# Attention of layer 0: four score banks and two job banks, with the causal mask added by VectorE

## The chip, the core and the metric

The kernel runs on one core of a Trainium2 chip. The metric is the device time of one execution in microseconds (us). Engines are named TensorE (PE in the rows; PEld are its weight loads), VectorE (DVE), ScalarE (ACT), GpSimd (POOL) and SyncE (SP).

## What is computed

The program is a decoder of two layers for 8 batches of 256 tokens with 256 channels. Its first layer is a long convolution, a causal cross-attention, and a mixture of experts; the second layer has two attentions without mask and experts again. Only the causal cross-attention is touched:

```python
def _L0_xattn_ref(q, k, v, Wq, Wk, Wv, Wo):
    NUM_HEADS = 16; D_K = 256 // NUM_HEADS
    qh = _split_heads(q @ Wq.T); kh = _split_heads(k @ Wk.T); vh = _split_heads(v @ Wv.T)
    scores = einsum('bhqd,bhkd->bhqk', qh, kh) / sqrt(D_K)
    scores = where(tril(ones((S, S))), scores, -inf)
    attn = softmax(scores, axis=-1)
    out = einsum('bhqk,bhkd->bhqd', attn, vh)
    return out.transpose(0, 2, 1, 3).reshape(B, S, 256) @ Wo.T
```

Its result is added to the stream and normalized.

## The kernel before

`twin_attention` makes this attention. A batch has 256 queries and 256 keys, as two tiles of 128 each, and 16 heads. The heads are worked in two halves (`m` is 0 or 1), each of four pairs of heads (`j` is 0 to 3). A pair uses one PSUM bank (512 f32 per partition, 256 for each head), and its matmuls use 32 rows of TensorE's array, other rows for each pair.

A half needs four sets of four banks. Sets s0 and s1 (function `score`) hold the scores of query tile 0 (against 128 keys) and query tile 1 (against 256 keys), with queries on the partitions; VectorE takes each query's negated maximum from them (`maximum`). Sets t0 and t1 (`mirror`) hold the same scores with keys on the partitions; the maxima, turned by matmuls (`turn_maxima`, then ScalarE's `maxima`), are added there by a matmul with ones, ScalarE takes the exponentials, and `gather` multiplies them with the values. Below, s01 is set s1 of half 0, s10 is set s0 of half 1, and so on. The maxima go through GpSimd in between, which splits them in three bf16 pieces in five dependent steps (`split_maxima`).

The causal mask is a matmul of the identity with a constant of 0 and -1e30, added to each bank by TensorE, in the score sets and in the mirror sets.

PSUM has eight banks. Six are for the sets, given out by the table `BANKS`, one row for each of the eight sets of a batch; one is for `gather`; and one, `j_bank`, is for all the small jobs: turning x (`turn_x`), queries and keys (`project_qk`), values (`project_v`), the turned maxima, the turned-back result (`to_tokens`), the turned context (`turn_context`) and the output projection (`tail`). Each of these must wait until the job before it is read out, which costs nothing where other work of TensorE lies between.

The order is written out by hand, for each engine, in a function `body(i, age, last)` that works on batch `i` while it ends the two batches before it: the second half's mirror sets of a batch and its `gather` come in the body of the next batch, and its `tail` in the one after. Each engine's queue is in order, and semaphores tie them together. `bank_free` makes a set wait for the reader of the set that had the bank before: for `max_ready` of VectorE, or for `exp_ready` of ScalarE. SyncE loads `cT` (the context of a batch) when `project_v` of the batch before has ended.

Of the kernel before, what the change touches and what calls it, by code (L numbers as in the profile page):

```python
# [26 lines left out]
P = 128  # L27
# [511 lines left out]
def twin_attention(nc, a, g, tag, w, *, cross, causal, project, scale, load_own=False, prefetch=None):  # L539
# [17 lines left out]
    BANKS = ((0, 1, 2, 3), (4, 5, 0, 1), (2, 3, 4, 5), (0, 1, 2, 3),  # L557
             (4, 5, 0, 1), (2, 3, 4, 5), (0, 1, 2, 3), (0, 1, 4, 5))
# [9 lines left out]
    with ExitStack() as stack:  # L568
# [41 lines left out]
        with nc.Block() as block:  # L610
# [16 lines left out]
            def _(pool):  # L627
# [53 lines left out]
            def _(pe):  # L681
                def turn_x(j):
                    pe.wait_ge(xb_ready, j + STEP)
                    for k in range(KC):
                        for t in range(QT):
                            last = nc.tensor.transpose(j_bank[:, k * S + t * P:k * S + (t + 1) * P],
                                                       xb[:, t, k * P:(k + 1) * P], g.ident[:, :])
                    last.then_inc(xT_ps, STEP)

                def project_qk(j, m):  # L690

# [8 lines left out]
                def project_v(j):  # L700

                    for t in range(QT):
                        for k in range(KC):
                            last = nc.tensor.matmul(j_bank[:, t * D:(t + 1) * D], cT[:, k, t * P:(t + 1) * P],
# [19 lines left out]
                def score(i, m, qt):  # L724
# [5 lines left out]
                    for j in range(PAIRS):  # L730
# [3 lines left out]
                                                alone[rows, m, :, 1, 0:seen], start=True, stop=not causal)  # L734
                        if not causal:
                            last.then_inc(s_ps, 1)
                    if causal:
                        for j in range(PAIRS):
                            nc.tensor.matmul(used[j][:, :, qt * P:(qt + 1) * P], g.ident16[:, :],  # L739
                                             g.causal16[:, :, :], start=False, stop=True).then_inc(s_ps, 1)  # L740

                def turn_maxima(i, m):

                    pe.wait_ge(pieces_ready, i + (m + 1) * HALF)
                    for c in range(2 * QT):
                        last = nc.tensor.matmul(j_bank[:, c * P:(c + 1) * P], pieces[:, c, :], g.ident16[:, :],
                                                start=True, stop=True)
# [40 lines left out]
                def to_tokens(i, m):  # L788

                    pe.wait_ge(raw_ready, i + (m + 1) * HALF)  # L790
                    for qt in range(QT):
                        for t in range(2):
                            c = (qt * 2 + t) * P
                            last = nc.tensor.transpose(j_bank[:, c:c + P],
# [3 lines left out]
                def turn_context(i):  # L798

                    pe.wait_ge(ctx_ready, i + STEP)  # L800
                    for k in range(KC):
                        for t in range(QT):
                            last = nc.tensor.transpose(j_bank[:, k * S + t * P:k * S + (t + 1) * P],
# [3 lines left out]
                def tail(i):  # L807

                    pe.wait_ge(ctxT_ready, i + STEP)
                    for qt in range(QT):  # L810
                        for k in range(KC):
                            last = nc.tensor.matmul(j_bank[:, qt * D:(qt + 1) * D], ctxT[:, k, qt * P:(qt + 1) * P],
# [9 lines left out]
                pe.wait_ge(filled, 2)  # L822

                def body(i, age, last):
                    score(i, 0, 0)
                    if age > 0:
                        if project and age > 1:
                            pe.wait_ge(ctxT_ready, i - STEP)
                        to_tokens(i - STEP, 0)
                        pe.wait_ge(ctx_ready, i - STEP + HALF)  # L830
                        turn_maxima(i - STEP, 1)
                        mirror(i - STEP, 1, 0, (i, 0))
                        if project and age > 1:
                            tail(i - 2 * STEP)
                        mirror(i - STEP, 1, 1, (i, 0))
                    if project and age > 1:
                        pe.wait_ge(norm.summed, i - STEP)
# [4 lines left out]
                    pe.wait_ge(qk_ready, i + STEP)  # L842
                    project_v(i)

                    score(i, 1, 0)
                    pe.wait_ge(v_ready, i + STEP)
                    if age > 0:
                        to_tokens(i - STEP, 1)
                        pe.wait_ge(ctx_ready, i)
                    turn_maxima(i, 0)  # L850
                    mirror(i, 0, 0, (i, 1))
                    if not last:
                        turn_x(i + STEP)
                    mirror(i, 0, 1, (i, 1))
                    if not last:
                        if cross:
                            pe.wait_ge(cT_loaded, i + 2 * STEP)
                        pe.wait_ge(xT_ready, i + 2 * STEP)
                        project_qk(i + STEP, 0)
                    score(i, 1, 1)  # L860
                    gather(i, 0)
                    if project and age > 0:
                        if not last:
                            pe.wait_ge(qk_ready, i + STEP + HALF)
# [3 lines left out]
                if project:  # L868
                    pe.wait_ge(ctxT_ready, last_base)
                to_tokens(last_base, 0)  # L870
                pe.wait_ge(ctx_ready, last_base + HALF)
                turn_maxima(last_base, 1)
                mirror(last_base, 1, 0, (B * STEP, 0))
                if project:
                    tail(last_base - STEP)
                mirror(last_base, 1, 1, (B * STEP, 0))
                gather(last_base, 1)
                if project:
                    pe.wait_ge(norm.summed, last_base)
                to_tokens(last_base, 1)  # L880
                if project:
                    turn_context(last_base)
                    tail(last_base)

            @block.scalar
            def _(act):
# [3 lines left out]
                def queries_keys(j, m):  # L890
                    act.wait_ge(qk_ps, j + (m + 1) * HALF)
# [7 lines left out]
                def maxima(i, m):  # L899
                    act.wait_ge(max_ps, i + (m + 1) * HALF)  # L900
                    wait_reuse(act, t_ps, i + m * HALF)
                    nc.scalar.activation(maxT[:, :, :], fold(j_bank[:, :], 2), ACT.Copy).then_inc(maxT_ready, HALF)
# [38 lines left out]
            def _(dve):  # L941
                def maximum(i, m, qt, j):
                    seen = first_key(qt)
                    dve.wait_ge(s_ps, i + m * HALF + qt * PAIRS + j + 1)
                    if qt == 0 and j == 0:
                        wait_reuse(dve, pieces_ready, i + (m + 1) * HALF - STEP)
                    src = fold(banks[BANKS[m * 4 + ORDER.index(f"s{qt}")][j]][:, :], 2)
                    nc.vector.tensor_reduce(neg_max[:, m, qt:2 * QT:QT, j], src[:, :, 0:seen],  # L948
                                            AX.X, ALU.max, negate=True).then_inc(max_ready, 1)

                def take_x(j):
                    dve.wait_ge(xT_ps, j + STEP)
                    wait_reuse(dve, v_ps, j)
                    nc.vector.tensor_copy(xT[:, :, :], fold(j_bank[:, :], KC)).then_inc(xT_ready, STEP)

                def values(j):
# [3 lines left out]
                                          j_bank[:, :].rearrange("p (t n c) -> p t n c", t=QT, c=DK))\  # L960
# [1884 lines left out]
```

## Time and profile before

| | |
|---|---|
| median of 3 runs | 2184.67 us (2183.85 to 2189.17) |
| profiled execution | 2183.49 us |
| its span | 2181.7 us |
| mean granted TensorE clock over the span | 0.835 |
| TensorE busy over the span | 1591.2 us (73%) |
| VectorE busy | 1385.0 us (63%) |
| ScalarE busy | 799.4 us (37%) |
| GpSimd busy | 679.4 us (31%) |

The span goes from the first to the last instruction; 1.8 us of the execution lie around it. The edited attention takes the part from about 151 to 400 us. In a row of a time line, a number in brackets is the idle time before the instruction, and the arrow says what ended it. Several equal instructions in a row are merged; the second number is then their busy time together. An f32 matmul is recorded as two.

### The profile page before, as it was taken

What the parts mean: (1) busy time and instruction counts of PE and PEld (TensorE: products, weight loads), DVE (VectorE), ACT (ScalarE), POOL (GpSimd) and SP (SyncE); (2) the same over time, 40 slices, a digit from 0 to 9 for tenths busy, and PEclk for the clock granted to TensorE, in tenths of its full rate; (3) what the DMA queues carried; (4) which work ended last, traced back from release to release, by engine and by line L of the source; (5) the groups of instructions that cost most, each with busy time, mean ns of one, the idle gap of its engine ahead of it and who ended that gap; (6) DMA issues with size and microseconds to landing.
All of it is one profiled execution on the core that took longest, in us unless ns stands there. A gap on an engine that the chain in (4) does not pass through costs nothing. (4 is left out here: it accounts for less than half of the span.)

```text
span 2181.7 us, 37723 instructions
## 1 busy us (share of the span) xinstructions
PE 1591.2 (73%) x9274; PEld 1045.4 (48%) x9275; DVE 1385.0 (63%) x4509; ACT 799.4 (37%) x1710; POOL 679.4 (31%) x903
## 2 busy tenths in 40 slices
PE   5979999579999947856565666566554258999990
PEld 4855555446776624433333333333332155666760
DVE  2544444444444435899999999999999443444436
ACT  1214444111111103747575757575765221111110
POOL 1321111023223214234444444444543402323221
PEclk9999999689999965878686868786765578999995
DMA  7400000311111124000000000000020051011103
GB/s 261 149 5 11 10 10 6 117 41 33 32 34 33 30 87 154 6 1 7 1 6 1 6 1 6 1 6 1 6 116 1 0 198 49 31 34 34 31 29 116
DMA packets 57878, 92.69 MB, mean 42 GB/s; under 512 B 5968, under 2 KB 47760, under 8 KB 57232
## 3 DMA queue, kind: packets, MB, share of 16 engines
q1 hardware_dynamic: 40944, 61.70, 8.1%
q0 software_dynamic: 7488, 20.46, 3.0%
q10 hardware_dynamic: 9312, 9.18, 1.4%
q14 instruction: 104, 0.85, 0.1%
q8 instruction: 30, 0.49, 0.1%
HBM read 74.81 MB, written 16.52 MB: 42 GB/s over the span
## 5 line engine op out<-in xcount | busy, mean ns | idle before, releaser
L1453 PE MATMUL c_t<-ident,c_prob 128*128 128x128 f32 x512 | 113.0, 360 | 305.8 <-POOL c_prob L1252 305.7
L1940 DVE MATCH_REPLACE8 w_up<-c_top,w_up 128x256 f32<-128x256 f32 x768 | 308.2, 408 | 1.6 <-issue 1.5
L1252 POOL TENSOR_TENSOR c_prob<-w_up,c_prob 128x512 f32<-128x512 f32 x128 | 162.6, 1270 | 447.6 <-ACT c_prob L1809 447.6
L2441 ACT ACTIVATE e_hid<-e_raw 128x512 f32<-128x512 f32 x156 | 98.3, 630 | 529.7 <-DVE e_raw L2471 529.7
L1936 DVE MAX8 c_top<-w_up 128x8 f32<-128x256 f32 x768 | 286.5, 413 | 3.3 <-DVE c_top L1936 3.2
L2391 PE MATMUL e_u<-w_up,e_xgT 128*128 x624 | 285.6, 601 | 1.9 <-DVE e_xgT L2451 1.4
L2412 PE MATMUL e_yb<-w_down,e_hidT 128*128 x1248 | 282.5, 379 | 1.1 <-DVE e_hidT L2459 1.1
L2412 PEld LDWEIGHTS e_yb<-w_down,e_hidT 128*128 128x128 f32 x1248 | 231.2, 190 | 30.7 <-issue 2.5
L1453 PEld LDWEIGHTS c_t<-ident,c_prob 128*128 128x128 f32 x512 | 72.9, 179 | 349.1 <-POOL c_prob L1252 291.5
L2471 DVE TENSOR_TENSOR e_raw<-e_u,r_bias_up 128x512 f32<-128x512 f32 x156 | 107.9, 692 | 147.3 <-PE e_u L2391 147.3
L1809 ACT ACTIVATE c_prob<-w_up,c_neg_max 128x256 f32<-128x256 f32 x256 | 115.8, 500 | 193.0 <-DVE w_up L1940 192.9
L2391 PEld LDWEIGHTS e_u<-w_up,e_xgT 128*128 128x128 f32 x624 | 114.1, 193 | 117.8 <-issue 117.8
L2479 DVE TENSOR_TENSOR e_y<-e_yb,e_bias_down 128x256 f32<-128x256 f32 x78 | 33.1, 424 | 215.9 <-PE e_yb L2412 215.9
L2355 POOL DMA_INDIRECT ys<-e_y,e_place x78 | 78.0, 1000 | 239.6 <-DVE e_y L2479 239.6
L2345 POOL DMA_INDIRECT e_xg<-x_rows,e_index x78 | 77.6, 995 | 201.5 <-PE e_x L2380 197.0
L1801 ACT ACTIVATE w_up<-w_down,c_neg_max 128x256 f32<-128x256 f32 x256 | 116.1, 500 | 4.6
L1936 DVE MAX8 c_top<-w_down 128x8 f32<-128x256 f32 x256 | 95.4, 414 | 20.1 <-issue 11.1
L948 DVE TENSOR_REDUCE c_neg_max<-c_b 128x2 f32<-128x256 f32 (+1 forms) x128 | 63.6, 551 | 67.3 <-PE c_b L739 66.2
L2459 DVE COPY e_hidT<-e_t 128x512 f32<-128x512 f32 x156 | 100.6, 686 | 4.2 <-PE e_t L2401 1.0
L1940 DVE MATCH_REPLACE8 w_up<-c_top,w_down 128x256 f32<-128x256 f32 x256 | 102.7, 408 | 0.0
L1921 DVE TENSOR_REDUCE s_neg_max<-s_b 128x2 f32<-128x512 f32 x128 | 79.0, 681 | 27.3 <-PE s_b L1380 27.3
L1816 ACT ACTIVATE w_up<-c_t 128x512 f32<-128x512 f32 x128 | 74.8, 584 | 40.3 <-PE c_t L1453 40.2
(315 smaller groups left out, 2841.1 us busy)
## 6 DMA issues: line engine op xcount, KB each, us to landing
w_up<-in_L_up SPq DMA_DIRECT2D x16, 1024.0 KB, 14.1
w_down<-in_L_down SPq DMA_DIRECT2D x16, 1024.0 KB, 12.0
r_bias_up<-in_L_b_up SPq DMA_DIRECT2D x2, 4096.0 KB, 18.6
c_cT<-in_ctxT SPq DMA_DIRECT2D x16, 256.0 KB, 2.7
x_rows<-x_all SPq DMA_DIRECT2D x2, 2048.0 KB, 8.9
w_down<-ys SPq DMA_DIRECT2D x16, 256.0 KB, 3.0
k_rows<-ys ACTq DMA_DIRECT2D x16, 256.0 KB, 2.8
x_all<-in_x ACTq DMA_DIRECT2D x1, 2048.0 KB, 13.0
```

The source lines that it names most:

```text
L1252: nc.gpsimd.tensor_tensor(prob[:, u % 2, :, :], kept[:, u % 2, :, :], prob[:, u % 2, :, :], ALU.subtract).then_inc(c_p_ready, 1)
L1453: last = nc.tensor.transpose(t_bank[:, c:c + P], prob[:, u % 2, h, kt * P:(kt + 1) * P], g.ident[:, :])
L1801: last = nc.scalar.activation(kept[:, u % 2, h, :], scores[:, u % HALF, h, :], ACT.Exp, bias=c_neg_max[:, u % 2, h:h + 1])
L1809: last = nc.scalar.activation(prob[:, u % 2, h, :], rest[:, u % 2, h, :], ACT.Exp, bias=c_neg_max[:, u % 2, h:h + 1])
L1921: nc.vector.tensor_reduce(neg_max[:, m, qt:2 * QT:QT, j], fold(banks[j][:, :], 2), AX.X, ALU.max, negate=True).then_inc(s_max_ready, 1)
L1936: nc.vector.max(top8[:, u % 2, h, r, :], src[h]).then_inc(top_step, 1)
L1940: last = nc.vector.match_replace(rest[:, u % 2, h, :], top8[:, u % 2, h, r, :], src[h], NEG)
L2391: last = nc.tensor.matmul(up_bank[c][:, :], xgT[:, k, :], g.w_up[:, bass.ds(at, 512)], start=k == 0, stop=k == KC - 1)
L2412: last = nc.tensor.matmul(y_bank[:, 0:D], hidT[:, n, :], g.w_down[:, bass.ds(at, D)], start=n == 0, stop=n == UC - 1)
L2441: nc.scalar.activation(hid[:, c * 512:(c + 1) * 512], raw[:, c * 512:(c + 1) * 512], func)\
L2459: nc.vector.tensor_copy(hidT[:, c * half:(c + 1) * half, :], fold(t_bank[c][:, :], half))\
L2471: nc.vector.tensor_tensor(raw[:, c * 512:(c + 1) * 512], up_bank[c][:, :], r.bias_up[:, bass.ds(e * U + c * 512, 512)], ALU.add)\
```

## The change

`j_bank` becomes two banks, `j_even` and `j_odd`, and the jobs use them in turn. The sets have four banks for that, the same four for all eight sets. The score matmuls are no longer followed by masks. In their place VectorE adds the mask from SBUF while it takes the maxima: one operation per head gives min(-(score + mask)) and also writes its elements back to the bank. The mirror sets keep their mask matmuls. The orders of TensorE and VectorE are changed: `project_v` moves from between s01 and s10 to between t0 and t1, `project_qk` of the next batch comes behind s11, `normalize` comes behind all four maxima of a set. Two GpSimd instructions more fill the mask at the start. The branches for other uses of the function fall away; it is used only once, with all of them true.

```diff
-    BANKS = ((0, 1, 2, 3), (4, 5, 0, 1), (2, 3, 4, 5), (0, 1, 2, 3),
-             (4, 5, 0, 1), (2, 3, 4, 5), (0, 1, 2, 3), (0, 1, 4, 5))
+    BANKS = ((0, 1, 2, 3),) * 8
+    BIG = 3e38
...
-        banks = [core.ps(f"{tag}_b{n}") for n in range(6)]
+        mask = core.sb(f"{tag}_mask", [P, S])
+        carrier = core.sem(f"{tag}_carrier")
+        banks = [core.ps(f"{tag}_b{n}") for n in range(PAIRS)]
         o_bank = core.ps(f"{tag}_o")
-        j_bank = core.ps(f"{tag}_j")
+        j_even, j_odd = (core.ps(f"{tag}_j{n}") for n in range(2))
...
                 take(0)
+                nc.gpsimd.memset(mask[:, 0:P], 0.0).then_inc(filled, 1)
+                nc.gpsimd.tensor_copy(mask[:, P:S], g.causal16[:, 0, :]).then_inc(filled, 1)
                 nc.gpsimd.memset(pieces[:, :, :], 0.0).then_inc(filled, 1)
                 nc.gpsimd.memset(val[:, :, :], 1.0).then_inc(filled, 1)
-                pool.wait_ge(filled, 2)
+                pool.wait_ge(filled, 4)
...
                         last = nc.tensor.matmul(used[j][:, :, 0:seen], both[rows, m, 0, qt * P:(qt + 1) * P],
-                                                alone[rows, m, :, 1, 0:seen], start=True, stop=not causal)
-                        if not causal:
-                            last.then_inc(s_ps, 1)
-                    if causal:
-                        for j in range(PAIRS):
-                            nc.tensor.matmul(used[j][:, :, qt * P:(qt + 1) * P], g.ident16[:, :],
-                                             g.causal16[:, :, :], start=False, stop=True).then_inc(s_ps, 1)
+                                                alone[rows, m, :, 1, 0:seen], start=True, stop=True)
+                        last.then_inc(s_ps, 1)
...
                     src = fold(banks[BANKS[m * 4 + ORDER.index(f"s{qt}")][j]][:, :], 2)
-                    nc.vector.tensor_reduce(neg_max[:, m, qt:2 * QT:QT, j], src[:, :, 0:seen],
-                                            AX.X, ALU.max, negate=True).then_inc(max_ready, 1)
+                    if causal:
+                        dve.sem_inc(carrier, 1)
+                        for h in range(2):
+                            last = nc.vector.tensor_tensor_reduce(
+                                src[:, h, 0:seen], src[:, h, 0:seen], mask[:, S - seen:S], -1.0, BIG,
+                                ALU.add, ALU.min, neg_max[:, m, qt + QT * h, j:j + 1])
+                        last.then_inc(max_ready, 1)
```

TensorE's order in the body of a batch with two batches before it, from s01 on. Before (L733 is `score`, L739 its masks, L781 `gather`, L704 `project_v`, L794 `to_tokens`, L746 `turn_maxima`, L757 `mirror`, L761 and L767 its masks and maxima; shapes are those of the result, per matmul):

```order
L733 MATMUL c_b<-c_alone,c_both 128x512 x4
L739 MATMUL c_b<-causal,ident 128x2x128 x4
L781 MATMUL c_o<-c_probT,c_val 32x128 x24
L704 MATMUL c_j<-c_wv,c_cT 128x256 x4
L733 MATMUL c_b<-c_alone,c_both 128x2x128 x4
L739 MATMUL c_b<-causal,ident 128x2x128 x4
L794 MATMUL c_j<-ident,c_raw 128x128 x4
L746 MATMUL c_j<-ident,c_pieces 128x128 x4
L757 MATMUL c_b<-c_alone,c_both 128x512 x4
```

The same place after the change (L739 is now `score`, L782 `gather`, L795 `to_tokens`, L747 `turn_maxima`, L758 `mirror` with L762 and L768, L710 `project_v`):

```order
L739 MATMUL c_b<-c_alone,c_both 128x512 x4
L782 MATMUL c_o<-c_probT,c_val 32x128 x24
L739 MATMUL c_b<-c_alone,c_both 128x2x128 x4
L795 MATMUL c_j<-ident,c_raw 128x128 x4
L747 MATMUL c_j<-ident,c_pieces 128x128 x4
L758 MATMUL c_b<-c_alone,c_both 128x512 x4
L762 MATMUL c_b<-causalT,ident 128x2x128 x4
L768 MATMUL c_b<-c_maxT,ones 128x512 x4
L710 MATMUL c_j<-c_wv,c_cT 128x256 x4
L758 MATMUL c_b<-c_alone,c_both 128x2x128 x4
```

The masks behind both score sets are gone, and `project_v` has moved from ahead of s10 to behind t0, so only `gather` lies between s01 and s10.

VectorE's order around the context product of half 1. Before (L948 is `maximum`, L966 and L969 `normalize`, L944 the count for its wait):

```order
L944 REGISTER_ALU
L948 TENSOR_REDUCE c_neg_max<-c_b 128x2
L966 RECIPROCAL c_inverse<-c_j 128x16
L969 TENSOR_TENSOR c_ctx<-c_j,c_inverse 128x2x128
L944 REGISTER_ALU
L948 TENSOR_REDUCE c_neg_max<-c_b 128x2
```

After (L951 is `maximum`, L974 and L977 `normalize`, L967 `values`, L962 `take_x`):

```order
L944 REGISTER_ALU
L951 ISA c_b,c_neg_max<-c_b,c_mask 128x128
L951 ISA c_neg_max 128x1
L951 ISA c_b,c_neg_max<-c_b,c_mask 128x128
L951 ISA c_neg_max 128x1
L974 RECIPROCAL c_inverse<-c_j 128x16
L977 TENSOR_TENSOR c_ctx<-c_j,c_inverse 128x2x128
L965 REGISTER_ALU
L967 COPY c_val<-c_j 128x32x16
L960 REGISTER_ALU
L962 COPY c_xT<-c_j 128x512
```

One instruction for a bank has become four, two operations of one head and two 128x1 instructions, and the product stands behind the fourth bank instead of the first.

## Rows read from the trace of the kernel before

**Rows 1.** Windows view: stretch, busy us of PE, PEld, DVE, ACT, POOL, then clock.

```profile
160.00:390.00 230.00, 208.40 (x2092) 128.00 (x2092) 104.59 (x231) 99.51 (x207) 29.70 (x100) 1.00 0.03 9
```

**Rows 2.** Time line, TensorE, one batch: start us, us, line, operation.

```profile
302.40 1.14 PE L733 MATMUL c_b<-c_alone,c_both 32*128 32x512 f32 x8
...
304.01 1.52 PE L781 MATMUL c_o<-c_probT,c_val 128*32 128x128 f32 x48
305.46 1.99 PE L704 MATMUL c_j<-c_wv,c_cT 128*128 128x256 f32 x8
307.38 0.71 PE L733 MATMUL c_b<-c_alone,c_both 32*128 32x256 f32 x8
...
308.48 0.60 PE L794 MATMUL c_j<-ident,c_raw 128*128 128x128 f32 x4
310.01 0.40 PE L746 MATMUL c_j<-ident,c_pieces 128*128 128x128 bf16 x4 [0.94 <-DVE c_ctx L969]
310.34 1.14 PE L757 MATMUL c_b<-c_alone,c_both 32*128 32x512 f32 x8
311.42 0.61 PE L761 MATMUL c_b<-causalT,ident 128*128 128x256 bf16 x4
311.96 0.39 PE L767 MATMUL c_b<-c_maxT,ones 32*128 32x512 bf16 x4
312.28 0.66 PE L686 MATMUL c_j<-ident,c_xb 128*128 128x128 f32 x4
312.87 1.34 PE L757 MATMUL c_b<-c_alone,c_both 32*128 32x256 f32 x8
314.14 0.61 PE L761 MATMUL c_b<-causalT,ident 128*128 128x256 bf16 x4
314.69 0.29 PE L767 MATMUL c_b<-c_maxT,ones 32*128 32x256 bf16 x4
314.90 1.13 PE L693 MATMUL c_j<-c_xT,c_wq 128*128 128x256 f32 x4
...
316.83 1.14 PE L733 MATMUL c_b<-c_alone,c_both 32*128 32x512 f32 x8
...
330.73 1.14 PE L733 MATMUL c_b<-c_alone,c_both 32*128 32x512 f32 x8
```

**Rows 3.** Time line, TensorE's weight loads, the late pair of t1.

```profile
313.52 0.29 PEld L757 LDWEIGHTS c_b<-c_alone,c_both 32*128 32x128 f32 x2 [0.20 <-ACT c_probT L910]
```

**Rows 4.** Groups by line and shape, VectorE, 160 to 390 us: busy us, mean ns.

```profile
L948 DVE TENSOR_REDUCE c_neg_max<-c_b 128x2 f32<-128x512 f32 x64 | 39.8, 685 | 58.0 <-PE c_b L739 58.0
L948 DVE TENSOR_REDUCE c_neg_max<-c_b 128x2 f32<-128x256 f32 x64 | 23.9, 418 | 9.3 <-PE c_b L739 8.2
...
L138 DVE BATCH_NORM_AGGREGATE c_moments<-c_stats 128x2 f32<-128x6 f32 x14 | 1.7, 166 | 1.9 <-DVE c_stats L133 1.8
```

**Rows 5.** Time line, VectorE, same batch.

```profile
303.79 2.49 DVE L948 TENSOR_REDUCE c_neg_max<-c_b 128x2 f32<-128x512 f32 x4 [2.42 <-PE c_b L739]
...
313.03 0.69 DVE L954 COPY c_xT<-c_j 128x512 f32<-128x512 f32 x1 [2.08 <-issue]
```

**Rows 6.** Time line, ScalarE, exponentials of t0 and t1, same batch.

```profile
312.38 2.06 ACT L910 ACTIVATE c_probT<-c_b 128x512 f32<-128x512 f32 x4 [1.28 <-PE c_b L767]
315.00 1.21 ACT L910 ACTIVATE c_probT<-c_b 128x256 f32<-128x256 f32 x4 [0.56 <-PE c_b L767]
```

**Rows 7.** Time line, GpSimd, the last of the five steps of pieces.

```profile
307.93 0.25 POOL L648 CAST c_pieces<-c_left 128x16 bf16<-128x16 f32 x1
```

**Rows 8.** Page, part 6: issues, KB each, us from issue to landing.

```profile
c_cT<-in_ctxT SPq DMA_DIRECT2D x16, 256.0 KB, 2.7
```

**Rows 9.** Time line, TensorE, s00 of the first three batches.

```profile
160.52 0.71 PE L733 MATMUL c_b<-c_alone,c_both 32*128 32x256 f32 x8 [1.94 <-ACT c_alone L895]
...
179.28 0.71 PE L733 MATMUL c_b<-c_alone,c_both 32*128 32x256 f32 x8
...
207.15 0.71 PE L733 MATMUL c_b<-c_alone,c_both 32*128 32x256 f32 x8
```

More of the change, by code:

```diff
@@ L745, in turn_maxima @@
                     for c in range(2 * QT):
-                        last = nc.tensor.matmul(j_bank[:, c * P:(c + 1) * P], pieces[:, c, :], g.ident16[:, :],
+                        last = nc.tensor.matmul(j_odd[:, c * P:(c + 1) * P], pieces[:, c, :], g.ident16[:, :],
                                                 start=True, stop=True)
@@ L850, in body @@
                     turn_maxima(i, 0)
                     mirror(i, 0, 0, (i, 1))
+                    if age > 0:
+                        pe.wait_ge(ctx_ready, i)
+                    project_v(i)
+                    mirror(i, 0, 1, (i, 1))
+                    pe.wait_ge(maxT_ready, i + HALF)
                     if not last:
                         turn_x(i + STEP)
-                    mirror(i, 0, 1, (i, 1))
+                    score(i, 1, 1)
                     if not last:
-                        if cross:
-                            pe.wait_ge(cT_loaded, i + 2 * STEP)
+                        pe.wait_ge(cT_loaded, i + 2 * STEP)
@@ L858, in body @@
                         pe.wait_ge(xT_ready, i + 2 * STEP)
+                        pe.wait_ge(v_ready, i + STEP)
                         project_qk(i + STEP, 0)
-                    score(i, 1, 1)
                     gather(i, 0)
-                    if project and age > 0:
-                        if not last:
-                            pe.wait_ge(qk_ready, i + STEP + HALF)
+                    if age > 0:
                         turn_context(i - STEP)
                 batches(pe, body)
-                if project:
-                    pe.wait_ge(ctxT_ready, last_base)
@@ L880, in _ @@
                 to_tokens(last_base, 1)
-                if project:
-                    turn_context(last_base)
-                    tail(last_base)
+                pe.wait_ge(maxT_ready, last_base + STEP)
+                turn_context(last_base)
+                tail(last_base)
             @block.scalar
@@ L981, in add @@
                     wait_reuse(dve, norm.done, i)
-                    nc.vector.tensor_tensor(norm.y[:, :, :], fold(j_bank[:, :], QT), fold(batch_of(g.x_all, i), QT),
+                    nc.vector.tensor_tensor(norm.y[:, :, :], fold(j_even[:, :], QT), fold(batch_of(g.x_all, i), QT),
                                             ALU.add).then_inc(norm.summed, STEP)
-                dve.wait_ge(filled, 2)
+                dve.wait_ge(filled, 4)
                 take_x(0)
                 def body(i, age, last):
-                    maximum(i, 0, 0, 0)
+                    for j in range(PAIRS):
+                        maximum(i, 0, 0, j)
                     if age > 0:
                         normalize(i - STEP, 0)
-                    for j in range(1, PAIRS):
-                        maximum(i, 0, 0, j)
                     if age > 1:
-                        if project:
-                            add(i - 2 * STEP)
-                            norm.vector_moments(nc, dve, i - 2 * STEP)
-                        else:
-                            norm.vector_scale(nc, dve, i - 2 * STEP, g.x_all)
+                        add(i - 2 * STEP)
+                        norm.vector_moments(nc, dve, i - 2 * STEP)
                     for j in range(PAIRS):
                         maximum(i, 0, 1, j)
-                    values(i)
-                    maximum(i, 1, 0, 0)
+                    for j in range(PAIRS):
+                        maximum(i, 1, 0, j)
                     if age > 0:
                         normalize(i - STEP, 1)
-                    for j in range(1, PAIRS):
-                        maximum(i, 1, 0, j)
+                    values(i)
                     if not last:
                         take_x(i + STEP)
-                    if project and age > 1:
+                    if age > 1:
                         norm.vector_scale(nc, dve, i - 2 * STEP, g.x_all)
@@ L1015, in body @@
                     if age > 0:
-                        if project:
-                            context(i - STEP)
-                        else:
-                            norm.vector_moments(nc, dve, i - STEP)
+                        context(i - STEP)
                 batches(dve, body)
```

57 lines of the change are left out of this document (30 added, 27 removed).

## Prediction

> **What bounds the kernel now.** I first read the busy times of the layer-0 cross-attention, 160 to 390 us, the only stretch that the edited function makes [rows 1]. The reader is to see that TensorE is busy for 208.4 of 230 us at full granted clock, VectorE for 104.6 and ScalarE for 99.5: TensorE's queue sets the pace. Then TensorE's time line of one batch [rows 2]. Set s01 starts at 302.40 and again at 330.73: a batch takes 28.33 us. In it stand four sets of four bf16 mask matmuls behind scores (s01 with its masks takes 304.01 - 302.40 = 1.61, against 1.08 for a set of that shape in 310.34 to 311.42, so masks 0.53; s10 with its masks takes 1.10, of which about 0.45 is masks), together 1.97 us, and two waits of turn_maxima for the context out of the one job bank, 0.94 each here. Last, the rows on VectorE, ScalarE and GpSimd that say how long each hand-over of a bank takes [rows 4 to 8].
>
> One thing in [rows 2, 3] decides this case. The four pairs of a score or mirror set use 32 rows of the array each and run side by side: the last two weight loads of set t1 come late, at 313.52, and the masks follow at 314.14. So one pair alone needs 0.62 us, as long as the whole set of that shape, and a 512-wide pair 1.08. If the banks come free one after another, the set ends a full pair length after the last of them is free.
>
> **What it removes.** The score masks, 1.97 us a batch, and the two waits, about 1.9. With nothing in their place a batch takes 24.5 us.
>
> **What it adds on VectorE.** Each TENSOR_REDUCE of a bank becomes two reduce operations of one head each, and each of these is two instructions, the operation and a 128x1 read-out (order rows of VectorE). The trace has neither. For the operation I take a reduce of its size: 685 ns for 512 elements and 418 for 256 is 1.04 ns an element, and four in a row take 2.49, so they follow each other every 0.60 us, which makes 0.335 for 256 and 0.20 for 128 elements [rows 4, 5]. For the read-out the nearest row is the other tiny operation with an SBUF result: pairs of BATCH_NORM_AGGREGATE are busy 1.7 us / 7 = 0.243, with 0.166 for one, so the second adds 0.08 [rows 4]. A bank then takes d0 = 2 x (0.20 + 0.08) = 0.56 us for s00 and s10 (0.335 before) and d1 = 2 x (0.335 + 0.08) = 0.83 for s01 and s11 (0.60 before). Bounds: below, a read-out that costs nothing, d0 = 0.40 and d1 = 0.67. Above, every instruction takes its whole duration, 2 x (0.285 + 0.166) = 0.90 and 2 x (0.418 + 0.166) = 1.17. I take the middle one because every VectorE run in these rows overlaps.
>
> The Trainium skill, Vector Engine (DVE) Microarchitecture Reference, section "Measured stream behaviour on trn2", gives about 75 ns per instruction after queue overlap, for programs of several micro-operations too; by it d0 would be 0.57 and d1 0.84, and by that rule the trace agrees (0.60 us for 512 elements leaves 67 ns).
>
> VectorE then has about 16 us a batch of 28 (104.6 / 8 = 13.1, less 63.7 / 8 for the maxima, plus 8 x 0.56 + 8 x 0.83), so it is not the bound by its sum. What counts is the ring of four banks: all eight sets of a batch use the same four, so every set waits for the reader of the set before it.
>
> **The schedule of one batch, by hand.** Time 0 is the start of s00 on TensorE; lengths are from [rows 2], hand-overs from [rows 3 to 8].
> - VectorE starts s00 at 0.78 (set 0.71, hand-over; the context copy of the batch before ends then too) and ends 4 d0 later, 3.02. The last bank is free 0.13 later (0.08 of duration past the pitch, 0.05 semaphore), 3.15. The last pair of t0 then needs 1.08, masks and maxima 0.86 (312.28 - 311.42): 5.09.
> - tail 1.92 (as project_v, 305.46 to 307.38): 7.01. ScalarE starts t0's exponentials 0.42 after t0's maxima matmuls (312.38 - 311.96 [rows 2, 6]) and needs 2.06: 7.25. The last pair of t1 starts 7.30, plus 0.62 and 0.76 (314.90 - 314.14): 8.68.
> - queries and keys 1.93: 10.61. s01 ends 1.14 later, VectorE starts at 11.80, ends 4 d1 later, 15.12. gather is hidden in this.
> - s10 must wait for these banks. VectorE reads it from 15.12 to 17.36; the last bank is free at 17.49. GpSimd's pieces are ready 1.95 after s01's last maximum (303.79 + 2.49 to 307.93 + 0.25, and a semaphore [rows 5, 7]), then turn_maxima 0.33: 17.49 as well. t0's last pair and the rest: 19.43.
> - project_v: 21.35. t1 as above, 3.59 behind t0: 23.02. ScalarE reads t1 from 0.31 after its maxima matmuls (23.12) to 24.33 [rows 6].
> - turn_x and s11. s11's last pair starts at 24.38, 25.46. The queries of the next batch stand behind it in the queue; xT would be ready at 24.5 (turn_x to copy 0.75, copy 0.69 [rows 2, 5]), and cT 2.7 us after its issue, about 24.2 [rows 8]. So what costs is s11, not the loads.
> - queries and keys 1.93, gather 1.45 (304.01 to 305.46), turn_context 0.59: 29.43, the next s00. s11's maxima (25.0 to 28.4) are done by then.
>
> So a batch takes 29.4 us against 28.33: **1.1 us longer**. The stalls are 1.6 us before t0, 2.1 before s10, 0.7 before turn_maxima, 0.8 before the queries and 0.3 twice before t1: 5.7, of which t1 has 0.6 now (1.27 for 0.62 at 312.87), so 5.1 new against the 3.9 that goes away.
>
> **The sum.** First batch: s00 starts 0.4 later, because two small GpSimd operations stand before the fill of val that the first xT copy waits for (at about 0.25 each, as the cast in [rows 7]); s01's maxima start at 3.8 and end at 7.1, and from there to the next s00 it is 14.1 (the schedule's 14.3, less turn_context, but the next keys are ready only then): 21.2 against 18.76 [rows 9], so +2.8 with the start. Second batch: 29.4 against 27.87 [rows 9], since t1 waits for the exponentials there even without a tail: +1.5. Five full batches: 5 x 1.1 = +5.5. Last batch and what follows: s11's maxima run to 28.0 and pieces come at 30.0, against 29.7 before, and 0.3 before the last t1: +0.6. Together +10.4 us. All other functions are as before, and start that much later. The profiled execution took 2183.49, so 2193.9; the median of the three runs is 1.2 above it, **2195**.
>
> With the lower bound for the read-out a full batch takes 28.15 and the sum is -0.9 + 1.6 + 0.3 - 1.3 = -0.3 us: 2184. With the upper one s10's maxima also pass GpSimd's path (+1.4), a batch takes 33.6, and the sum is 6.9 + 5.7 + 5 x 5.3 + 6.1 = +45: 2230.
>
> **The rivals.**
> - *The instructions of VectorE do not overlap* (the upper bound): 2230. For it: two instructions per head where there was one per bank, and a read-out that follows its own reduction. Against it: 2.49 us for four reduces of 0.685 [rows 4, 5]. The Trainium skill speaks for it, VectorE: DVE Perf Modes, section "The DRAIN you can't avoid": the next operation does not start until the pipe is empty, so operation count is what to save; the trace does not agree for plain reduces, which start 0.09 us before the one in front has ended. Chance 0.2, with values in between.
> - *The read-out is hidden* in the reduction: no change, 2184 to 2190. For it: it has one element. Chance 0.23.
> - *Faster: the ring does not bind.* If the pairs of a set that waits took less than 0.62 and 1.08 us when alone, or VectorE read two heads as fast as one 256-element reduce, the queue alone would bind: 24.5 us a batch, 3.8 saved in each of five, about 27 us in all, 2158. Half of that, 2171, is as far as I believe it. It decides once the stalls of a batch fall from my 5.7 us to about 2.5: the five full batches must win some 11 us, as the ends lose 5. Against it: the late pair at 313.52. Chance 0.12.
> - *My schedule*, 2188 to 2205: chance 0.45.
>
> **How the numbers follow.** A measurement of this kernel can tell about 0.3%, 6.6 us, from no change. The likeliest is 2195, with slower by more than 0.3% at 0.65 (the schedule and the first rival), same 0.23, faster 0.12. The range goes from 2182, just past no change, to 2218, a little under halfway from 2205 to the upper bound and beyond it; what is outside is most of the faster case and the end of the first rival.
>
> **What the changed profile would show.** TensorE's time line: s01 to s01 29.4 us; idle time before t0 (L758) and s10 (L739) that a VectorE maximum ends, about 1.6 and 2.1 us; none left before turn_maxima that the context product ends. VectorE: 256 operations of L951 at starts 0.28 and 0.415 apart, with 256 tiny ones between. s11 followed by queries without a wait for xT. The prediction is wrong if a bank takes much less than 0.5 or more than 0.7 us for s00, or if the last pair's length does not show behind the last bank.

## The result and the profile after

| | before | after |
|---|---|---|
| median of 4 runs each | 2184.86 us (2183.85 to 2189.17) | 2206.26 us (2205.77 to 2208.07) |
| profiled execution | 2183.49 us, span 2181.7 | 2208.07 us, span 2206.3 |
| mean granted TensorE clock | 0.835 | 0.827 |

The ratio is 1.0101, with a 95% interval of 1.0089 to 1.0114: 21.4 us slower, where the forecast was 10.4. The time lies in the range, but the change is twice as large as was worked out.

The page of the profile after, busy time of each engine, and the granted clock in 40 slices (tenths of full speed):

```profile
PE 1625.3 (74%) x9146; PEld 1062.7 (48%) x9147; DVE 1403.8 (64%) x4893; ACT 799.1 (36%) x1710; POOL 680.2 (31%) x905
...
PEclk9998999769999976777777877787766578999995
```

TensorE is busy for 34.1 us more than before (1591.2), though 128 mask matmuls (32 score sets of four) have left its queue. The attention alone, from the start of the first copy of xb on GpSimd to the start of the last addition on VectorE, first in the trace of before, then in that of after (time line rows: start us, us):

```profile
151.52 0.61 POOL L630 COPY c_xb<-x_all 128x512 f32<-128x512 f32 x1 [2.56 <-POOLq L60]
...
394.80 0.69 DVE L982 TENSOR_TENSOR c_y<-c_j,x_all 128x512 f32<-128x512 f32 x1 [3.79 <-PE c_j L812]
```

```profile
153.99 0.61 POOL L633 COPY c_xb<-x_all 128x512 f32<-128x512 f32 x1 [2.55 <-POOLq L60]
...
421.38 0.69 DVE L990 TENSOR_TENSOR c_y<-c_j,x_all 128x512 f32<-128x512 f32 x1 [3.64 <-PE c_j L813]
```

It takes 267.39 us instead of 243.28, 24.1 more. (The rest of these two executions differs by 0.5 in all. The profiled ones are 1.4 us below and 1.8 above their medians, so they lie 24.6 apart and the medians 21.4.) From one s01 to the next the seven intervals are 33.39, 30.93, 30.85, 30.79, 30.83, 30.78, 30.75; before they were 25.57, 28.40, four times 28.33, 28.23. So the first interval lost 7.8, the six others 15.0 together, and start and end the 1.3 that is left.

TensorE's time line of one batch after the change, for [rows 2]:

```profile
311.77 0.93 PE L739 MATMUL c_b<-c_alone,c_both 32*128 32x256 f32 x8
...
313.44 2.57 PE L758 MATMUL c_b<-c_alone,c_both 32*128 32x512 f32 x8
315.95 0.61 PE L762 MATMUL c_b<-causalT,ident 128*128 128x256 bf16 x4
...
...
318.74 0.98 PE L758 MATMUL c_b<-c_alone,c_both 32*128 32x256 f32 x8
...
322.34 1.14 PE L739 MATMUL c_b<-c_alone,c_both 32*128 32x512 f32 x8
...
324.86 2.71 PE L739 MATMUL c_b<-c_alone,c_both 32*128 32x256 f32 x8
327.50 0.66 PE L795 MATMUL c_j<-ident,c_raw 128*128 128x128 f32 x4
328.79 0.61 PE L747 MATMUL c_j<-ident,c_pieces 128*128 128x128 bf16 x4 [0.63 <-POOL c_pieces L651]
329.32 2.09 PE L758 MATMUL c_b<-c_alone,c_both 32*128 32x512 f32 x8
331.35 0.97 PE L762 MATMUL c_b<-causalT,ident 128*128 128x256 bf16 x4
...
336.76 1.89 PE L739 MATMUL c_b<-c_alone,c_both 32*128 32x512 f32 x8
```

Two things are to be seen. First, the waits for banks do not stand as idle time in brackets, since a set's pairs are merged; they make the set long: t0 2.57 where it needs 1.14, s10 2.71 for 0.71, s11 1.89 for 1.14, t1 0.98 for 0.71. The weight loads of s10's last two pairs show it: VectorE gives a bank back every 0.77 us, and each pair is loaded when its bank comes:

```profile
326.11 0.29 PEld L739 LDWEIGHTS c_b<-c_alone,c_both 32*128 32x128 f32 x2 [0.47 <-DVE c_neg_max L951]
326.88 0.29 PEld L739 LDWEIGHTS c_b<-c_alone,c_both 32*128 32x128 f32 x2 [0.47 <-DVE c_neg_max L951]
```

The second thing: t0 of half 0 at 329.32 takes 2.09, its masks behind it 0.97, and turn_maxima ahead of it 0.61, where the same rows of before have 1.14, 0.61 and 0.40 [rows 2]. A mask matmul waits for no bank, so 0.97 for 0.61 is no wait. The windows view of this stretch (columns as in [rows 1]; the clock is the third number from the right) says what it is:

```profile
160.00:390.00 230.00, 219.64 (x1759) 131.16 (x1757) 113.49 (x581) 91.18 (x189) 27.35 (x93) 0.93 0.03 9
...
324.80:328.70 3.90, 3.22 (x20) 1.59 (x12) 3.90 (x29) 0.60 (x1) 1.20 (x5) 1.00 0.00 0
328.70:329.30 0.60, 0.51 (x4) 0.34 (x4) 0.51 (x4) 0.00 (x0) 0.03 (x1) 0.51 0.00 0
329.30:330.30 1.00, 1.00 (x5) 0.52 (x8) 0.14 (x1) 0.60 (x1) 0.00 (x0) 0.50 0.00 0
330.30:331.30 1.00, 1.00 (x8) 0.00 (x0) 0.00 (x0) 0.00 (x0) 0.00 (x0) 0.50 0.00 0
331.30:332.60 1.30, 1.30 (x13) 0.56 (x9) 0.00 (x0) 0.00 (x0) 0.00 (x0) 0.68 0.00 0
332.60:334.50 1.90, 1.90 (x13) 1.41 (x9) 0.00 (x0) 1.83 (x4) 0.00 (x0) 1.00 0.00 0
```

From 328.7 to about 332.1 TensorE's granted clock is 0.50, the 1.2 GHz level, and otherwise 1.00, 2.4 GHz. Ahead of the fall, from 324.8, stand the long s10, a to_tokens, and 0.63 us of nothing. The 3.22 us busy of 3.90 count s10's pairs one behind the other, each on 32 rows of the array; side by side the four take 0.71. This comes in every batch, in batch 1 twice; over 160 to 390 us the clock is 0.93, where it was 1.00 [rows 1]. The Trainium skill, TensorE: Matmul & The Clock Gate, section "A second HAM failure mode: psum-queue depth-cycling", describes such a case: a kernel that cycles through PSUM banks idles briefly between groups of matmuls, often enough that its clock goes up and down between the two levels. By that rule the trace agrees: the clock falls behind a set that waits for its banks. What lowers it, the pause or the pairs that run alone, no run here separates.

VectorE's groups by shape, 160 to 390 us, for [rows 4]:

```profile
L951 DVE CUSTOM_DVE_ANT_0 c_b<-c_b,c_mask 128x256 f32<-128x256 f32 x120 | 46.5, 459 | 29.5 <-PE c_b L739 29.5
L951 DVE DVE_READ_ACCUMULATOR2_ANT c_neg_max<- 128x1 f32 x247 | 34.3, 139 | 0.0
L951 DVE CUSTOM_DVE_ANT_0 c_b<-c_b,c_mask 128x128 f32<-128x128 f32 x128 | 32.9, 327 | 9.4 <-PE c_b L739 8.8
```

and its time line at s00 and s01, for [rows 5]:

```profile
312.75 0.30 DVE L951 CUSTOM_DVE_ANT_0 c_b<-c_b,c_mask 128x128 f32<-128x128 f32 x1
312.96 0.14 DVE L951 DVE_READ_ACCUMULATOR2_ANT c_neg_max<- 128x1 f32 x1
312.96 0.33 DVE L951 CUSTOM_DVE_ANT_0 c_b<-c_b,c_mask 128x128 f32<-128x128 f32 x1
313.21 0.14 DVE L951 DVE_READ_ACCUMULATOR2_ANT c_neg_max<- 128x1 f32 x1
...
314.71 0.14 DVE L951 DVE_READ_ACCUMULATOR2_ANT c_neg_max<- 128x1 f32 x1
...
324.39 0.46 DVE L951 CUSTOM_DVE_ANT_0 c_b<-c_b,c_mask 128x256 f32<-128x256 f32 x1
324.77 0.14 DVE L951 DVE_READ_ACCUMULATOR2_ANT c_neg_max<- 128x1 f32 x1
```

A read-out starts together with the next operation, and the pairs follow each other every 0.25 us for 128 elements and every 0.38 for 256. A bank costs d0 = 0.50 and d1 = 0.765; the sum had 0.56 and 0.83.

### The profile page after: what moved, and what is told of

Same layout as the page of the kernel before. It is cut to its first block and busy times, and to the rows that moved or that the text cites. A ratio compares the mean times of both kernels' runs of the same rounds, so it can differ in the third digit from the quotient of the medians.

```text
span 2206.3 us, 37947 instructions
## 1 busy us (share of the span) xinstructions
PE 1625.3 (74%) x9146; PEld 1062.7 (48%) x9147; DVE 1403.8 (64%) x4893; ACT 799.1 (36%) x1710; POOL 680.2 (31%) x905
## 5 line engine op out<-in xcount | busy, mean ns | idle before, releaser
L951 DVE CUSTOM_DVE_ANT_0 c_b<-c_b,c_mask 128x128 f32<-128x128 f32 (+1 forms) x256 | 81.8, 393 | 41.2 <-PE c_b L739 40.6
L1921 DVE TENSOR_REDUCE s_neg_max<-s_b 128x2 f32<-128x512 f32 x128 | 79.0, 682 | 27.2 <-PE s_b L1380 27.2
```

The lines of the kernel that those rows point to most:

```text
L951: last = nc.vector.tensor_tensor_reduce(src[:, h, 0:seen], src[:, h, 0:seen], mask[:, S - seen:S], -1.0, BIG, ALU.add, ALU.min, neg_max[:, ...
```

## The experiments

Two theories stood after this profile. **The clock:** the ring of four banks costs about what the schedule said, and the rest of the loss is TensorE at half clock behind the new waits. **The ring:** the hand-overs cost more than the schedule said, and the clock is a by-stander. Each ratio is that to the kernel before, measured beside it on the same chip. "Attention" is measured as above, and "interval" is from s01 to s01; before has 243.28 and 28.33.

**Keep TensorE busy ahead of s10.** The changed kernel, with 14 dummy bf16 matmuls of 128x256 into a bank that nothing else uses:

```diff
                         gather(i - STEP, 1)
+                        fill(14)
 
                     score(i, 1, 0)
```

> The changed kernel with 14 extra bf16 matmuls (128x256, into the eighth bank, read by nobody) between gather and s10, where TensorE waits about 2 us for VectorE; about 0.11 us each, 1.5 us in all, less than the wait. Theory 1 (the clock): the granted clock falls to half for 3.4 us in each batch, behind this wait, and set t0, which follows, takes 2.09 + 1.03 us for 1.08 + 0.54, so the fall costs about 1.8 us of the 30.8 us of a batch. With TensorE occupied in the wait the clock stays at 1.00, a batch takes 28.9 to 29.1 us, and the time is 2193 to 2196. Theory 2 (the ring and VectorE's price make all of the loss, the slow stretch lies beside other work): no change or up to 1 us a batch more, 2206 to 2213.

Measured: 2200.17 us (2195.76 to 2201.76), ratio 1.0072 (1.0053 to 1.0091). The last five intervals are 29.67 to 29.69, at a clock of 1.00, where they were 30.8; the first two batches still have falls. The kernel does some 1.7 us more work in each batch and is 6 us faster. The fillers end late, so s10 itself is delayed. Theory one holds in sign but not in size (28.9 to 29.1 us a batch were expected), and 29.7 is an upper bound for the ring at full clock.

**Fewer fillers.** The same with 8 in place of 14.

> The changed kernel with 8 extra matmuls ahead of s10 (0.9 us) in place of the 14 of the first run. There the clock stayed at 1.00 in the full batches, which took 29.68 us for 30.83, but the filler ended so late that VectorE stood idle for 0.6 us before s10. Clock theory: with 8 it still stays at 1.00 and the 0.6 us are saved too: 29.1 us a batch, 2194 to 2197. If the filler itself, not the clock, moved something: 29.7 or more. If 8 are too few to keep the clock, 30.8 again, 2206.

Measured: 2197.74 us (2193.97 to 2204.48), ratio 1.0067 (1.0041 to 1.0094). Eight are too few to keep the clock in every batch, and this makes it the cleanest measurement of the study: one kernel, one execution, three batches in a row (windows view):

```profile
229.23:260.04 30.81, 30.12 (x257) 18.56 (x256) 15.84 (x78) 12.34 (x26) 3.98 (x13) 0.94 0.03 10
260.04:289.38 29.34, 28.65 (x258) 18.24 (x257) 15.83 (x78) 12.34 (x26) 3.98 (x13) 1.00 0.03 9
289.38:318.71 29.33, 28.64 (x257) 18.21 (x256) 15.84 (x78) 12.34 (x26) 3.98 (x13) 1.00 0.03 9
```

A batch with a fall takes 30.81, one without 29.34. VectorE, ScalarE and GpSimd are busy for the same times in both; only TensorE's own times differ, its busy time by as much as the length. In the time line the difference stands in three rows, first in the batch with the fall, then in the next:

```profile
235.66 0.59 PE L752 MATMUL c_j<-ident,c_pieces 128*128 128x128 bf16 x4 [0.62 <-POOL c_pieces L652]
236.19 2.09 PE L763 MATMUL c_b<-c_alone,c_both 32*128 32x512 f32 x8
238.21 1.03 PE L767 MATMUL c_b<-causalT,ident 128*128 128x256 bf16 x4
...
266.48 0.40 PE L752 MATMUL c_j<-ident,c_pieces 128*128 128x128 bf16 x4 [0.62 <-POOL c_pieces L652]
266.81 1.22 PE L763 MATMUL c_b<-c_alone,c_both 32*128 32x512 f32 x8
267.96 0.61 PE L767 MATMUL c_b<-causalT,ident 128*128 128x256 bf16 x4
```

So **a fall costs 1.5 us**, and the ring at full clock takes 29.3 us; the schedule by hand had 29.43.

**Fill the first two batches too.** To the run with 14 it adds fillers where the first batches wait: 14 between t0 and t1 in batch 1, and in batch 0 16 ahead of s10 and 9 ahead of turn_maxima. The edit is against the changed kernel:

```diff
+                        else:
+                            fill(14)
                         mirror(i - STEP, 1, 1, (i, 0))
...
                         gather(i - STEP, 1)
+                        fill(14)
+                    else:
+                        fill(16)
 
                     score(i, 1, 0)
...
+                    else:
+                        fill(9)
                     turn_maxima(i, 0)
```

> The changed kernel with 14 dummy matmuls ahead of s10 in the full batches, and dummy matmuls in batches 0 and 1 too: 16 ahead of s10 and 9 ahead of turn_maxima in batch 0, 14 ahead of t1 in batch 1. It asks how much of the 7.8 us that the first interval lost is the clock. If all of what my sum lacked there is the clock (forecast +2.4 and +1.5 for the intervals of the first two batches), the first interval falls from 33.4 to 28.5 to 30, and the time from 2200 to about 2196. If it is the ring with short fillers of work, which the sum under-counted, it stays at 31.5 to 33 at full clock, and the time at 2198 to 2200.

Measured: 2193.94 us (2188.79 to 2197.15), ratio 1.0036 (1.0024 to 1.0047), attention 257.69. The windows view:

```profile
160.00:390.00 230.00, 222.66 (x1993) 142.50 (x1993) 118.53 (x598) 94.79 (x198) 27.43 (x93) 0.99 0.03 9
```

The first interval is 29.62, where it was 33.39 in the changed kernel and 25.57 before: of its 7.8 us of loss 3.8 were the clock, and 4.05 are the ring (with what the fillers themselves delay).

With this kernel the 24.1 us of the attention part into two. By the intervals the clock has 3.8 us in the first and 1.5 in each of the six others, 12.8, and batch 7 has one more fall behind the last s01 (its t0 starts at 390.84 and takes 2.09): 14.3 for the clock and 9.8 for the ring. By the totals: the fillers delay s10 by some 0.35 in each of seven batches (29.68 against 29.33), and this execution has a half-clock stretch between its first s00 and s01 that the changed kernel's does not have there (3.77 us from one to the other against 2.57). 257.69 less 2.45 and 1.2 is 254.0, so 10.8 are the ring and 13.3 the clock. The ring thus costs some 10 to 11 us, and the clock 13 to 14.

**Each half of the change alone.** First the banks and the order without the masks on VectorE:

```diff
-                                                alone[rows, m, :, 1, 0:seen], start=True, stop=True)
-                        last.then_inc(s_ps, 1)
+                                                alone[rows, m, :, 1, 0:seen], start=True, stop=False)
+                    for j in range(PAIRS):
+                        nc.tensor.matmul(used[j][:, :, qt * P:(qt + 1) * P], g.ident16[:, :],
+                                         g.causal16[:, :, :], start=False, stop=True).then_inc(s_ps, 1)
...
-                    if causal:
-                        dve.sem_inc(carrier, 1)
-                        for h in range(2):
-                            last = nc.vector.tensor_tensor_reduce(
...
+                    nc.vector.tensor_reduce(neg_max[:, m, qt:2 * QT:QT, j], src[:, :, 0:seen],
+                                            AX.X, ALU.max, negate=True).then_inc(max_ready, 1)
```

> The changed kernel with the masks back on TensorE (four mask matmuls behind each score set) and one TENSOR_REDUCE a bank, so the four set banks, the two job banks and the new order alone. By my schedule with d0 = 0.335 and d1 = 0.60: VectorE starts s00 0.3 later, t0 is ready at 4.4, s01's maxima end at 13.7, s10's at 16.3 and a batch takes 28.9 us if the clock holds, 28.33 before: 2189. If the loss is VectorE's new price, this is at 2185 or below. If the clock falls here too, a batch takes about 30.7 and the time is 2203 to 2206.

Measured: 2189.02 us (2186.25 to 2194.4), ratio 1.0024 (1.0013 to 1.0034), interval 28.74 at a clock of 1.00 (28.9 expected), attention 250.07. Then the masks on VectorE alone, in the kernel before with its six set banks and one job bank:

> The kernel before with six set banks, one job bank and the old order, only the score masks moved from TensorE to VectorE (two custom operations and two read-outs a bank). TensorE loses 1.97 us of work a batch; VectorE gets 0.165 us a bank more (0.25 and 0.38 us measured for a pair of instructions). If TensorE's queue sets the pace with six banks: a batch takes 26.4 to 27.3 us, the time 2170 to 2178. If VectorE's price is what makes the change slow, this is slower than before too, 2190 or more.

Measured: 2188.72 us (2185.98 to 2197.84), ratio 1.0027 (1.0014 to 1.0040), intervals 28.40 and 29.9 in turn, attention 255.10. It lies between the two expectations (26.4 to 27.3 us a batch, or 2190 us and more) and meets neither. At full clock VectorE's masks thus win nothing (28.40 against 28.33), though TensorE has 1.97 us less to do. Its time line around s10 and s00 shows where most of that went:

```profile
299.99 0.66 PE L794 MATMUL c_j<-ident,c_raw 128*128 128x128 f32 x4 [1.18 <-DVE c_ctxT L981]
301.69 0.40 PE L746 MATMUL c_j<-ident,c_pieces 128*128 128x128 bf16 x4 [1.04 <-DVE c_ctx L973]
302.01 2.25 PE L757 MATMUL c_b<-c_alone,c_both 32*128 32x512 f32 x8
304.20 1.03 PE L761 MATMUL c_b<-causalT,ident 128*128 128x256 bf16 x4
...
331.59 0.40 PE L746 MATMUL c_j<-ident,c_pieces 128*128 128x128 bf16 x4 [1.04 <-DVE c_ctx L973]
331.92 1.30 PE L757 MATMUL c_b<-c_alone,c_both 32*128 32x512 f32 x8
333.15 0.61 PE L761 MATMUL c_b<-causalT,ident 128*128 128x256 bf16 x4
```

The masks had covered the read-out of the one job bank: before, to_tokens did not wait, and now it waits 1.18; turn_maxima waits 1.04 as it did before (at 323.21 there). VectorE's price has a part in it too, since this read-out stands behind its maxima of s11, which take 3.02 us here (from 296.23 to 299.25) and took 2.42 before (from 318.22 to 320.64):

```profile
296.23 0.43 DVE L950 CUSTOM_DVE_ANT_0 c_b<-c_b,c_mask 128x256 f32<-128x256 f32 x1 [3.77 <-PE c_b L738]
...
299.25 0.68 DVE L981 COPY c_ctxT<-c_j 128x512 f32<-128x512 f32 x1
```

And the same wait is followed by half clock in one batch (2.25, 1.03) and not in the next (1.30, 0.61). Neither half pays alone: they cost some 5 and 6 us, and together 21.

**Undo the ring by one bank.** Four set banks, two job banks and the gather make seven; the eighth is spare. The changed kernel with five, in rotation:

```diff
-    BANKS = ((0, 1, 2, 3),) * 8
+    BANKS = ((0, 1, 2, 3), (4, 0, 1, 2), (3, 4, 0, 1), (2, 3, 4, 0),
+             (1, 2, 3, 4), (0, 1, 2, 3), (4, 0, 1, 2), (3, 4, 0, 1))
```

> The changed kernel with five set banks in rotation (the eighth PSUM bank is free there). The first pair of each set finds a bank that was not used by the set before it, and each other pair waits for a bank freed one step earlier, so the last pair starts one bank's reading (0.50 or 0.77 us) earlier. By the ring theory the waits before t0 and s10 shrink by 0.5 and 0.8 us: 28.2 us a batch if the clock then holds, 2189; if the clock still falls, about 29.5 to 30, 2198 to 2202. If the ring does not matter: 2206.

Measured: 2186.97 us (2182.42 to 2192.18), ratio 1.0016 (1.0004 to 1.0028), attention 249.87; intervals 27.94 at full clock and 29.5 with a fall. One bank is worth 1.4 us a batch (29.33 to 27.94), and with it a full batch without a fall beats before, though s10 still waits (first row) and GpSimd's pieces come late (second row):

```profile
315.33 1.94 PE L740 MATMUL c_b<-c_alone,c_both 32*128 32x256 f32 x8
...
319.25 0.40 PE L748 MATMUL c_j<-ident,c_pieces 128*128 128x128 bf16 x4 [1.39 <-POOL c_pieces L652]
```

**Give VectorE s01 sooner.** The kernel with five banks, with s01 ahead of the queries and keys of half 1 (`score(i, 0, 1)` moved up over `project_qk(i, 1)`), so that VectorE begins 1.9 us sooner:

> The changed kernel with five set banks and s01 moved ahead of the queries and keys of half 1. With five banks a batch took 27.94 us at full clock, of which TensorE waited 1.3 before s10 and 1.4 before turn_maxima for the pieces; both hang on the start of s01. Here s01 starts 1.9 us earlier, waits itself about 1.1 for t1's exponentials, and the queries lie between it and s10. Chain theory: 26.5 to 27.2 us a batch, clock at 1.00, 2172 to 2178. Rival (TensorE's waits only move to s01): 27.9, 2185.

Measured: 2184.96 us (2182.15 to 2187.38), ratio 1.0003 (0.9994 to 1.0013), interval 27.76. A miss: 26.5 to 27.2 was expected. The wait moved, s01 itself now waits for its banks:

```profile
308.59 2.30 PE L740 MATMUL c_b<-c_alone,c_both 32*128 32x512 f32 x8
```

The same with TensorE's masks:

> As the last one, with the masks on TensorE and one TENSOR_REDUCE a bank. TensorE has 2.0 us more to do in a batch, VectorE 2.6 less. If the chain through VectorE binds there: equal or faster than the last one. If TensorE's queue binds: 27.3 to 28 us a batch, 2179 to 2184.

Measured: 2185.30 us (2182.39 to 2191.46), ratio 1.0011 (1.0000 to 1.0022), interval 28.0. The early s01 does not pay there either.

**Five set banks, two job banks, masks left on TensorE.** Both parts that hurt are undone, and the second job bank stays:

> Four set banks and masks on TensorE took 28.74 us a batch; here a fifth set bank in rotation is added. Ring theory: the waits before t0 and s10 shrink by a bank's reading, 0.34 and 0.60 us, of which one mask time is lost: 27.9 to 28.3 us a batch and the clock at 1.00 throughout, 2181 to 2185. Rival (the hand-over through GpSimd sets the batch): 28.7, 2189.

Measured: 2182.34 us (2175.97 to 2184.39), ratio 0.9989 (0.9978 to 1.0000), attention 241.27. The interval is 27.41, 0.92 below before and below the 27.9 to 28.3 that were expected, but the first one is 29.87 instead of 25.57, with half clock at t0 of batch 0 and again at the queries and keys of batch 1. The last runs go for that: `project_v` back between s01 and s10 in batch 0 alone,

```diff
                         gather(i - STEP, 1)
+                    else:
+                        project_v(i)
...
                     if age > 0:
                         pe.wait_ge(ctx_ready, i)
-                    project_v(i)
+                        project_v(i)
```

and in the second one six and eight dummy matmuls at the waits of batches 0 and 1.

> The kernel with five set banks, two job banks and the masks on TensorE, with one move: in batch 0 alone project_v stands between s01 and s10 again. That kernel gained 0.9 us in each full batch on the kernel before (27.41 against 28.33) and lost 4.3 in the first interval (29.87 against 25.57). Theory (the loss comes from TensorE having little to do while it waits for s01's maxima in batch 0, which makes s10 long and lets the clock fall for t0): batch 0 goes as in the kernel before, t0 at 1.14 instead of 2.09, first interval 26.5 to 28, attention 238.5 to 240, time 2179 to 2181, ratio about 0.998. Rival (the loss is in batch 1, where t1 waits for the exponentials with no tail in between and the clock falls there too): first interval stays above 29, time 2182 to 2183, ratio 0.999.

Measured: 2180.52 us (2176.54 to 2184.47), ratio 0.9978 (0.9968 to 0.9989), first interval 26.71, attention 239.77. One move of real work brought back 3.2 us of the first interval, and the half clock in both batches is gone: t0 of batch 0 starts about as late, but takes its full-clock time, where without the move it took 2.09 (first row; the second row is that of the kernel with the move):

```profile
170.85 2.09 PE L761 MATMUL c_b<-c_alone,c_both 32*128 32x512 f32 x8
```

```profile
171.05 1.14 PE L761 MATMUL c_b<-c_alone,c_both 32*128 32x512 f32 x8
```

The whole attention is only 1.5 us shorter: the part behind the last s01 takes 36.4 us in this execution, at a clock of 0.91, and took 34.0 without the move, at 0.97. Why it differs was not looked into.

> As the run with project_v early, and in batches 0 and 1 TensorE also has dummy matmuls of 128x256 into the idle odd job bank where it waits: six ahead of turn_maxima in batch 0, eight between t0 and t1 in batch 1. Theory of the clock: no stretch at half clock from batch 0's t0 to batch 1's queries, first interval 26 to 27, time 2177.5 to 2180, ratio 0.997 to 0.998. Rival (the fall in those batches follows from the light seconds before, not from the waits): same as the run beside it.

Measured: 2177.85 us (2173.66 to 2184.57), ratio 0.9969 (0.9954 to 0.9984), first interval 26.71, attention 239.01. The profiled execution has the same first interval as its neighbour, which had no half clock left in batches 0 and 1 either, so the fillers had nothing to do there; the intervals of the two ratios overlap. Both versions beat the kernel before and the changed one.

## Why the prediction was wrong, step by step

- **The clock, the step that failed.** The schedule used every TensorE length at "full granted clock", since [rows 1] had 1.00 throughout, and never asked if that holds once TensorE waits more; half clock stood at nothing in the sum. It does not hold: the changed kernel has a fall in each batch, two in the first interval, and a fall costs 1.5 us. Shown by one kernel with and without it (30.81 and 29.34), by fillers that make the kernel faster, and by the 13 to 14 of the 24.1 us that go with the clock. [rows 1] is the clock of an order with some 2.5 us of stalls a batch (the 1.9 and 0.6 of the prediction); it says nothing of a ring with 5.7.
- **The ring, right.** Interval at full clock 29.33, worked out 29.43. The places were right too: t0 1.43 us longer than its work (forecast 1.6), s10 2.0 (2.1), 0.63 before turn_maxima (0.7), s11 0.75 ahead of the queries (0.8), t1 twice 0.27 (0.3). The wait for the context before turn_maxima is gone, as forecast, and the queries do not wait for xT.
- **The late pair, right.** VectorE's last read-out of s00 ends at 314.71 + 0.14 = 314.85, and t0's masks start at 315.95: 1.10 us later, where the schedule had 1.08 for the last pair alone and 0.05 for a semaphore.
- **VectorE's price, slightly too high.** Start to start 0.25 and 0.38 against 0.28 and 0.415. A read-out adds 0.05 us, not 0.08, to the 0.20 and 0.335 worked out for the operation. The schedule did not become shorter by it because VectorE starts s00 0.98 us after TensorE, not 0.78. The rival of instructions that do not overlap is refuted. A hidden read-out would have given 0.20 and 0.335: the measured pitch lies between that rival and the value taken, nearer to the latter.
- **The first and last batches.** From s00 of batch 0 to s00 of batch 2, for which the sum had 3.9, the changed kernel takes 9.7 us more than before (56.31 against 46.63). With all fillers it is 6.0, of which 1.2 are the half clock ahead of the first s01. So the term was 0.9 short at full clock, in part by the fillers' own delay, and missed about 5 us of half clock. The 0.4 for the start did not come: s00 starts 8.99 us behind the first copy of xb, and before it was 9.00. From the last s01 on it takes 37.51 instead of 35.84, 1.7 more with the fall of batch 7 in it, against 0.6 worked out.
- **Slips.** The 0.84 given beside d1 should be 0.83, and the stalls as listed add up to 5.8, not 5.7; nothing hangs on either.
- **The rival on the other side** (the ring doesn't bind) is refuted for four banks, and comes true in part with five: intervals of 27.9 without a fall, or 27.4 with the masks left where they were.

## What to carry to other kernels

A granted clock of 1.00 in the profile belongs to the order of work that was profiled. When a change gives the bounding TensorE queue new waits, price them twice: the wait itself, and the work behind it at half clock; here that more than doubled the loss in the attention. What helped such a queue here was one bank more (1.4 us a batch) and real work moved into the wait (3.2 us of the first interval for one projection). Taking work off TensorE won nothing where that work had covered a read-out.

## What the runs showed of the hardware

- TensorE fell to 1.2 GHz behind a stretch that counts as busy for 3.22 of 3.90 us, though for 2.71 of them with pairs of 32 rows one behind the other, and with 0.63 us idle at its end; no long idle time stands ahead of it. A fall costs 1.5 us: rows of 0.40, 1.22 and 0.61 us become 0.59, 2.09 and 1.03.
- The same wait in the same kernel is followed by a fall in one batch and not in the next (8 fillers; masks alone, in turn). What decides between them was not settled.
- VectorE's two-input operation with a running minimum, which also writes its 128 or 256 elements to PSUM, takes 327 and 459 ns, and its 128x1 read-out 139 ns, but operation and read-out together repeat every 0.25 and 0.38 us. Taking 1.04 ns an element off leaves 0.117 us for the two. The Trainium skill, Vector Engine (DVE) Microarchitecture Reference, section "Measured stream behaviour on trn2", gives about 75 ns an instruction behind the queue's overlap; the trace has 59, and the measurement decides.
